# A depthwise convolution on TensorE: four of sixteen chunk pairs moved to ScalarE and GpSimd

### What does this kernel compute?

```python
def ffn(x, w1, conv_w, conv_b, w2):          # x: layer-normed input
    h = bit_linear(x, w1)                    # 1024 -> 4096, x in 8 bits, w1 ternary
    h = depthwise_conv1d(h, conv_w, conv_b)  # 3 taps along the sequence, per channel
    h = silu(h)
    return bit_linear(h, w2)                 # 4096 -> 1024
# around it:
s = decayed_linear_attention(xn, basis, ...)
out = x + s * silu(ffn(xn, ...))
```

### What does the change do?

The pairs 1, 5, 9 and 13 of every group are no longer convolved on TensorE. For these, ScalarE writes the middle tap with its bias into an fp32 tile, GpSimd multiplies the left neighbour by its weight, adds it, and does the same with the right neighbour (four operations over 512 elements a partition), and ScalarE then applies SiLU to the two chunks in one instruction. The other twelve pairs stay on TensorE and share the two PSUM banks in turn. GpSimd builds 12 diagonal blocks of 768 elements a partition in place of 8 of 1536.

```diff
+G_PAIRS = [1, 5, 9, 13]
+T_PAIRS = [n for n in range(NP) if n not in G_PAIRS]
...
-    diag = sbuf("diag", [128, HC * 3, 128], F16)
+    diag = sbuf("diag", [128, len(T_CHUNKS) * 3, 128], F16)
+    yv = [sbuf("yv%d" % i, [128, 2, GT], F32) for i in range(2)]
+    yt = sbuf("yt", [128, 2, GT], F32)
...
         def cv(i, n):
+            if n in G_PAIRS:
+                return
+            j = T_PAIRS.index(n)
+            q = len(T_PAIRS) * i + j
...
         def silu(i, n):
+            if n in G_PAIRS:
+                q = len(G_PAIRS) * i + G_PAIRS.index(n)
+                s.wait_ge(S["yw"], 4 * q + 4)
+                s.activation(out=ring[i % 3][:, 2 * n:2 * n + 2, 1:GT + 1],
+                             in_=yv[q % 2][:, :, :],
+                             func=AF.Silu).then_inc(S["sil"], 1)
+                return
...
+        def center(i, n):
+            q = len(G_PAIRS) * i + G_PAIRS.index(n)
+            s.wait_ge(S["hev"], 16 * i + n + 1)
...
+            for cc in range(2):
+                c = 2 * n + cc
+                inst = copy(yv[q % 2][:, cc, :], ring[i % 3][:, c, 1:GT + 1],
+                            scale=convw[:, 3 * c + 1:3 * c + 2],
+                            bias=convb[:, c:c + 1])
+            inst.then_inc(S["yc"], 1)
...
+                u = k - 16
+                if 0 <= u < 16 * NG and u % 16 in G_PAIRS:
+                    center(u // 16, u % 16)
...
+        def conv_g(i, n):
+            q = len(G_PAIRS) * i + G_PAIRS.index(n)
+            gp.wait_ge(S["yc"], q + 1)
+            gp.wait_ge(S["rh"], min(i + 1, NG))
+            if i == 2:
+                gp.wait_ge(S["re2"], 1)
+            gp.wait_ge(S["lh"], 8 * i + n // 2 + 1)
+            y, t2 = yv[q % 2][:, :, :], yt[:, :, :]
+            for kk, n_w in ((0, 4 * q), (2, 4 * q + 2)):
+                w = convw[:, 6 * n:6 * n + 6].rearrange("p (c k) -> p c k", c=2)
+                gp.tensor_tensor(
+                    out=t2, in0=ring[i % 3][:, 2 * n:2 * n + 2, kk:kk + GT],
+                    in1=w[:, :, kk].unsqueeze(2).broadcast_to([128, 2, GT]),
+                    op=ALU.mult).then_inc(S["yw"], 1)
+                gp.wait_ge(S["yw"], n_w + 1)
+                inst = gp.tensor_tensor(out=y, in0=y, in1=t2, op=ALU.add)
+                inst.then_inc(S["yw"], 1)
+                gp.wait_ge(S["yw"], n_w + 2)
...
                 if 1 <= p <= NG and m % 2 == 1:
                     left_edge(p - 1, m // 2)
+                if 1 <= p <= NG and m in G_PAIRS:
+                    conv_g(p - 1, m)
                 if m == 7 and 0 <= p + 2 < NG:
                     newton(p + 2)
```

More of the change, by code:

```diff
@@ L40 @@
 SCG = 34
+G_PAIRS = [1, 5, 9, 13]
+T_PAIRS = [n for n in range(NP) if n not in G_PAIRS]
+T_CHUNKS = [2 * n + cc for n in T_PAIRS for cc in range(2)]
 W1_ORDER = [0, 1, 15] + list(range(2, 15))
@@ L107, in build_nc @@
     diag_at = top
-    diag = sbuf("diag", [128, HC * 3, 128], F16)
+    diag = sbuf("diag", [128, len(T_CHUNKS) * 3, 128], F16)
+    yv = [sbuf("yv%d" % i, [128, 2, GT], F32) for i in range(2)]
+    yt = sbuf("yt", [128, 2, GT], F32)
+    assert top == diag_at + 8192 * 3
     w2q_at = top
@@ L169, in build_nc @@
     psE, psF, psG, psH = ps["E"], ps["F"], ps["G"], ps["H"]
-    names = ["const", "xl", "xr", "st",
+    names = ["yc", "yw", "const", "xl", "xr", "st",
              "vs", "cst", "sum1", "w1m", "w1q", "w2m", "w2q", "bn", "xq",
@@ L341, in cv @@
             if i == 0:
-                t.wait_ge(S["dg"], n // 2 + 1)
-            if 16 * i + n >= 2:
-                t.wait_ge(S["sil"], 16 * i + n - 1)
+                t.wait_ge(S["dg"], j // 2 + 1)
+            if q >= 2:
+                t.wait_ge(S["sil"], 16 * ((q - 2) // len(T_PAIRS))
+                          + T_PAIRS[(q - 2) % len(T_PAIRS)] + 1)
             for cc in range(2):
                 for kk in range(3):
-                    mm = t.matmul(out=psCD[n % 2][:, cc * 256:(cc + 1) * 256],
-                                  lhsT=diag[:, (2 * n + cc) * 3 + kk, :],
+                    mm = t.matmul(out=psCD[q % 2][:, cc * 256:(cc + 1) * 256],
+                                  lhsT=diag[:, (2 * j + cc) * 3 + kk, :],
                                   rhs=ring[i % 3][:, 2 * n + cc, kk:kk + GT],
@@ L859, in silu @@
                 s.wait_ge(S["rh"], min(i + 2, NG))
-            s.wait_ge(S["pcv"], 16 * i + n + 1)
+            if n in G_PAIRS:
[5 more added lines that the diff above has]
+                return
+            q = len(T_PAIRS) * i + T_PAIRS.index(n)
+            s.wait_ge(S["pcv"], q + 1)
             for cc in range(2):
@@ L863, in silu @@
                     out=ring[i % 3][:, 2 * n + cc, 1:GT + 1],
-                    in_=psCD[n % 2][:, cc * 256:(cc + 1) * 256], func=AF.Silu,
+                    in_=psCD[q % 2][:, cc * 256:(cc + 1) * 256], func=AF.Silu,
                     bias=convb[:, 2 * n + cc:2 * n + cc + 1])
             inst.then_inc(S["sil"], 1)
+        def center(i, n):
+            q = len(G_PAIRS) * i + G_PAIRS.index(n)
+            s.wait_ge(S["hev"], 16 * i + n + 1)
+            if q == 0:
+                s.wait_ge(S["w1q"], 1 + W1_ORDER.index(8))
+                s.wait_ge(S["ws2"], 16)
+            if q >= 2:
+                s.wait_ge(S["sil"], 16 * ((q - 2) // len(G_PAIRS))
+                          + G_PAIRS[(q - 2) % len(G_PAIRS)] + 1)
+            for cc in range(2):
[4 more added lines that the diff above has]
+            inst.then_inc(S["yc"], 1)
         def magnitudes(i, b):
@@ L1032, in gpsimd_program @@
                     gp.wait_ge(S["ws2"], 7)
[L1033 to L1039, removed]
+                    for b in range(len(T_PAIRS) // 2):
+                        for n in T_PAIRS[2 * b:2 * b + 2]:
+                            j = T_PAIRS.index(n)
+                            inst = gp.tensor_tensor(
+                                out=diag[:, 6 * j:6 * j + 6, :],
+                                in0=eyef.ap().unsqueeze(1).broadcast_to([128, 6, 128]),
+                                in1=convw[:, 6 * n:6 * n + 6].unsqueeze(2
+                                    ).broadcast_to([128, 6, 128]),
+                                op=ALU.mult)
+                        inst.then_inc(S["dg"], 1)
                 if 1 <= p <= NG and m % 2 == 1:
                     left_edge(p - 1, m // 2)
+                if 1 <= p <= NG and m in G_PAIRS:
+                    conv_g(p - 1, m)
                 if m == 7 and 0 <= p + 2 < NG:
```

### What does the profiler show before the change?

How to read it: one execution, slowest core, us unless ns; L and a number is a source line. 1 busy time by engine, 2 the same in 40 slices (tenths; PEclk the granted TensorE clock), 3 DMA queues, 4 the chain that set the end, 5 groups by cost and what they waited for, 6 DMA issues and landing times.

```text
span 1340.2 us, 24902 instructions; the slowest of 8 cores (1330.3 to 1340.2 us)
## 1 busy us (share of the span) xinstructions
PE 1182.4 (88%) x8666; PEld 836.1 (62%) x8666; DVE 879.0 (66%) x1294; ACT 666.3 (50%) x1097; POOL 179.0 (13%) x381
## 2 busy tenths in 40 slices
PE   0236577689999999999999999999999999999997
PEld 0124366567777777777777777777777777776543
DVE  3878868874857575666657484857575755646664
ACT  1247788744554545454545454454545454433530
POOL 0001903020202020110201020202020200000000
PEclk9997799889999999999999999999999999999999
DMA  8826723401010101010101101010101000000102
GB/s 246 272 105 222 280 90 135 185 17 64 33 64 33 56 9 64 33 64 33 64 33 41 56 33 64 33 64 33 64 17 60 22 33 32 33 32 33 64 36 75
DMA packets 23449, 97.94 MB, mean 73 GB/s; under 512 B 2848, under 2 KB 5536, under 8 KB 17952
## 3 DMA queue, kind: packets, MB, share of 16 engines
q1 hardware_dynamic: 23328, 96.35, 20.9%
HBM read 79.56 MB, written 16.78 MB: 72 GB/s over the span
## 4 chain that ended last, share of the span: by engine, by line
PE 79%; DVE 8%; issue 4%; ACT 4%; DMA 3%; POOL 1%; SPq 1%; DVEq 0%; ACTq 0%; POOLq 0%
PE psE L361 16%; PE psF L361 16%; PE psA L328 16%; PE psB L328 15%; PE psC L347 6%; PE psD L347 6%; DVE sb_raw L527 1%; DMA sb_raw<-w2r 1%; DMA sb_raw<-w1r 1%; ACT sb_raw L811 1%; PE psH L313 1%; DVE sb_sums L598 1%; PE psG L313 1%; DVE sb_bst L549 1%; DVE sb_qs L687 1%
## 5 line engine op out<-in xcount | busy, mean ns | idle before, releaser
L361 PE MATMUL psE<-sb_w2q,sb_h 128*128 128x512 fp8e4 x1024 | 388.2, 379 | 7.5 <-ACT sb_g L900 4.2
L361 PE MATMUL psF<-sb_w2q,sb_h 128*128 128x512 fp8e4 x1024 | 388.2, 379 | 0.0
L328 PE MATMUL psA<-sb_xqT,sb_w1q 128*128 128x256 bf16 x2048 | 256.2, 281 | 22.2 <-DVE sb_w1q L527 18.6
L328 PE MATMUL psB<-sb_xqT,sb_w1q 128*128 128x256 bf16 x2048 | 253.5, 279 | 21.5 <-DVE sb_w1q L527 19.0
L328 PEld LDWEIGHTS psA<-sb_xqT,sb_w1q 128*128 128x128 fp8e4 x2048 | 205.1, 101 | 76.0 <-issue 24.9
L328 PEld LDWEIGHTS psB<-sb_xqT,sb_w1q 128*128 128x128 fp8e4 x2048 | 203.9, 100 | 74.1 <-issue 23.7
L862 ACT ACTIVATE sb_h<-psD,sb_convb 128x256 f16<-128x256 f32 x256 | 107.8, 474 | 232.6 <-PE psD L347 232.6
L862 ACT ACTIVATE sb_h<-psC,sb_convb 128x256 f16<-128x256 f32 x256 | 107.7, 474 | 215.6 <-PE psC L347 215.6
L640 DVE TENSOR_TENSOR sb_h<-psB,sb_scolb 128x512 f16<-128x512 f32 x128 | 88.5, 691 | 140.7 <-PE psB L328 140.7
L687 DVE TENSOR_TENSOR sb_qs<-sb_h,sb_rb 128x1024 f32<-128x1024 f16 x128 | 156.4, 1222 | 21.3 <-ACT sb_rb L811 12.6
L361 PEld LDWEIGHTS psE<-sb_w2q,sb_h 128*128 128x128 f16 x1024 | 100.4, 98 | 110.1 <-issue 13.9
(11 more groups left out here) (130 smaller groups left out, 1106.5 us busy)
## 6 DMA issues: line engine op xcount, KB each, us to landing
sb_raw<-w2r SPq DMA_DIRECT2D x26, 1024.0 KB, 6.2
sb_xin<-x SPq DMA_DIRECT2D x16, 1024.0 KB, 4.9
sb_raw<-w1r SPq DMA_DIRECT2D x16, 1024.0 KB, 16.7
sb_xres<-x SPq DMA_DIRECT2D x32, 512.0 KB, 4.0
out<-sb_g SPq DMA_DIRECT2D x32, 512.0 KB, 2.9
sb_basis_f<-basis SPq DMA_DIRECT2D x1, 512.0 KB, 8.6
sb_basisT_f<-basisT SPq DMA_DIRECT2D x1, 512.0 KB, 8.6
sb_coef_f<-qc SPq DMA_DIRECT2D x1, 128.0 KB, 3.1
```

The costliest lines, as they stand in the source:

```text
L328: mm = t.matmul(out=psAB[m % 2][:, cc * 256:(cc + 1) * 256], lhsT=w1q[:, 2 * m + cc, dk, :], rhs=xqT[p % 2][:, dk, :], start=(dk == 0), st ...
L361: mm = t.matmul(out=bank[:, 0:512], lhsT=ring[i % 3][:, c, 1 + tl * 128: 129 + tl * 128], rhs=w2q[:, c, o:o + 512], start=(c == 0), stop=( ...
```

### What were the times without the change?

| | before |
|---|---|
| time, median of 3 runs | 1342.27 us (1341.99 to 1344.89) |
| profiled execution: time / span of its slowest core | 1341.77 / 1340.2 us |
| busy over the span: PE / DVE / ACT / POOL | 88% / 66% / 50% / 13% |
| chain that ended last: PE / DVE / issue / ACT | 79% / 8% / 4% / 4% |
| mean granted TensorE clock, slowest core | 0.976 |

### Did it help?

Faster: a run takes 0.7% less time than it did.

| | before | after |
|---|---|---|
| time, median | 1343.58 us (4 runs) | 1333.24 us (4 runs, 1331.94 to 1336.19) |
| ratio after / before | | 0.993, 95% interval 0.9917 to 0.9944 |
| profiled execution: time / span of its slowest core | 1341.77 / 1340.2 us | 1332.87 / 1331.3 us |
| busy in the span: PE / DVE / ACT / POOL | 1182.4 / 879.0 / 666.3 / 179.0 us | 1147.0 / 976.9 / 708.9 / 558.4 us |

The change made the kernel faster by 10 us, a quarter of the 42 us that leave TensorE. All times compared here are of fast runs: one of the four runs of the experiment with pair 3, further down, came out slow (1393.11 us, with a granted clock of 0.91 on the cores of one die) and is left out of its median.

What follows compares the result with a forecast made beforehand. The prediction took TensorE alone to set the time in the steady stretch. It summed 1342 - 36 saved + 4 of stalls + 3 at the start = 1313 us, between 1303 and 1333.

Steps and rivals of the forecast that it cites:

- The saving: On TensorE: 0.65 us a moved pair, 42 us for 64, some 36 us of it where TensorE is full.
- The hiding of GpSimd and ScalarE: Each phase: GpSimd's about 20 us more and ScalarE's 2 to 3 us more fit into idle time.
- The lengthening of VectorE: Steady state: hold-ups with GpSimd may add 5 to 8 us to VectorE's 43 us a phase.
- has a step in hand: Steady phases: VectorE waits for TensorE before evictions, so under half a microsecond of stall a phase, some 4 us in all.
- The end: Last phases: no cost of their own in the sum; about 14 of 16 groups taken as convolved where TensorE is full.
- The start: First two convolved phases: GpSimd's products delay Newton steps, 3 us net against the quarter of diagonal building saved.
- The rival of the prediction: Evictions pushed past their slack: 0.9 us TensorE stall at each of 64 moved pairs, 58 against 42 saved, 1358 us; slower 0.09.

### Why was the prediction wrong?

**The main cause.** Many of VectorE's operations and those of GpSimd exclude each other, so GpSimd's four products and sums of a pair lengthen VectorE's work, and TensorE waits for VectorE in places where VectorE had almost no slack. With GpSimd's operations cut to four elements, which leaves out nearly all of the outer taps, and all other work kept, the kernel took 1301.18 us; with them at full length 1333.24. So 32 us of the 42 that the change saves on TensorE are given back to the length of these operations. In the traces of the slowest cores 13.6 of them lie in phases 3 to 14, 7.3 from phase 15 on and 6.6 in phases 0 to 2; 3.8 more lie before the first eviction, where the change does nothing and the cores of one run differ by more than that. With the whole convolution left on TensorE, and GpSimd's operations run beside it for results that nobody waits for, the kernel took 1366.2 us against 1342.79: alone they cost 23.4 us.

The forecast was 1313 us, between 1303 and 1333: 1342 before, less 36 saved, plus 4 of stalls behind VectorE and 3 at the start. The direction was right, and the time came out 20 us higher, just above the range.

**The saving** was put at 0.65 us a pair and some 36 us where TensorE is full. The price was right: a steady phase takes 71.39 us before and 68.75 with GpSimd's operations cut to four elements, which is four times 0.66. But with these all 42 us arrive, the end and the start included, and not 36. That these 6 us were left out of the sum made the forecast miss by less; that is luck.

**The hiding of GpSimd and ScalarE** (about 20 us and 2 to 3 us a phase in idle time) was right as to their own work. In phases 4 to 14 GpSimd's busy time rose by 24 us a phase (9.0 to 33.1), ScalarE's by 2.6 (35.2 to 37.8), and TensorE waited for neither between 390 and 1100 us.

**The lengthening of VectorE** was put at 5 to 8 us a phase. It is 6.8 (46.4 to 53.2 us), inside that. It was worked out for a phase of 68 us, half of a stretch of 136; the phase before takes 71.39, which changes little here.

**The step that failed** is the next one: that VectorE "has a step in hand", so that this costs under half a microsecond a phase, some 4 us in all. The step in hand was read off the idle time of VectorE before its evictions. That idle time is real, but TensorE also waits for VectorE elsewhere: the attention product of step 7 reads the tile `qfT`, which VectorE scales right after its fullest stretch, and before the change `qfT` was done only 0.77 us ahead of the product. GpSimd's operations for pair 5 fell on just that stretch and made it 1.84 us longer, and the product waited 1.05 us. Over phases 3 to 14 all of this is 838.6 - 825.0 = 13.6 us against the kernel with four elements. With pair 3 on GpSimd in place of pair 5, nothing else changed, the wait was gone, phases 3 to 14 took 826.0 us, a phase 68.84 in place of 69.83, and the kernel 1316.93 us.

**The end** was not in the sum as a cost; it was taken as a stretch where TensorE is full. There VectorE's quantizing feeds TensorE with little ahead, and the 165.0 us from phase 15 on became 169.9, where 162.6 are had with four elements: 7.3 us. GpSimd's operations alone, beside the whole convolution, made it 171.3.

**The start** was put at 3 us of net cost against the saved diagonal building. It came out about even, 222.7 us for phases 0 to 2 against 222.0. With GpSimd's operations cut to four elements it takes 216.1, so their length costs 6.6 us there, covered by what was saved. Whether TensorE loses them to VectorE or to late answers of GpSimd is open: GpSimd's operations alone, beside the whole convolution, made the start 1.9 us longer, less than the cores of one run differ.

**The rival of the prediction**, 0.9 us of stall at each moved pair and 1358 us, had the right mechanism and too many places: in the steady phases one pair of the four met a stretch without slack, 1.05 us of wait, and the other three were absorbed but for 0.3 us between 390 and 1100 us.

The Trainium skill states the mechanism ("SBUF — State Buffer", section "Who interferes with whom"): VectorE and GpSimd share a pair of ports under an exclusive lock, taken by VectorE's two-port modes and, against GpSimd's reads, by its operations with two SBUF inputs; whoever comes second blocks fully. The trace agrees: every rounding and quantizing product that began beside one of GpSimd's operations ended a fixed 0.55 or 1.08 us after it, the rounding of SBUF data went from 0.686 to 0.853 us on average and the product of two SBUF tiles from 1.221 to 1.399, while evictions from PSUM (0.691 and 0.686) and statistics (0.680 and 0.675) stayed.

### What carries over to other kernels?

Work given to an idle GpSimd can also be paid by VectorE, in operations that become longer in the profile without becoming more: here each of the 256 long operations of GpSimd added some 0.4 us to VectorE (98 us in all). Before moving work there, look not at VectorE's mean idle time but at every wait of the bottleneck engine for VectorE, also those that are now zero, and read how far ahead of each VectorE is done. Then place GpSimd's operations beside stretches with slack, or beside operations of VectorE that they don't hold up (here evictions from PSUM and statistics): the choice of one pair, 3 in place of 5, took the kernel from 1333.24 to 1316.93 us. Of these 16 us 12.6 are seen in phases 3 to 14.

### What was not expected?

At the end of the kernel after, TensorE ran slower for a while after a wait. In the second products of the last groups it stood idle for 4.11 us, until VectorE's quantized values came at 1256.78. Products of 512 columns then first started every 0.22 us, and from 1257.86 to 1261.3 mostly every 0.43. In the windows of the kernel after, the granted clock (the number before the DMA share) falls in that stretch and is back after it:

```profile
1252.00:1257.00 5.00, 0.89 (x9) 0.48 (x7) 4.79 (x4) 2.25 (x4) 2.76 (x4) 1.00 0.48 160
1257.88:1261.29 3.41, 3.41 (x9) 1.00 (x8) 2.67 (x5) 1.43 (x2) 0.00 (x0) 0.50 0.01 2
1262.00:1266.00 4.00, 4.00 (x26) 2.42 (x25) 3.88 (x3) 1.56 (x4) 3.55 (x3) 1.00 0.02 4
```

A granted clock of 0.50 is 1.2 GHz, half of the 2.4 before and after, as the doubled distance between starts says. Some eight products at 0.21 us extra are 1.7 us more of TensorE's time. In the kernel before, and with GpSimd's operations cut to four elements, TensorE waits for no more than 1.2 us at a time from phase 15 on, and the granted clock stays at 1.00 until the last 4 us. The later wait of the kernel after, 2.59 us until 1270.16, is not followed by a fall.

That the 1.7 us cost the kernel anything is not shown. From 1253.56 to 1270.16 the chain that ended last runs through VectorE, and at its end TensorE, slowed or not, had to wait for it.
